# Part of an elementwise add moves from GpSimd to accumulating DMAs, and more chunk sums are formed

### What does this kernel compute?

```python
dg, db = conditions @ down_gamma, conditions @ down_beta
ug, ub = conditions @ up_gamma, conditions @ up_beta
w_down = down_project[None] * dg[:, None, :] + db[:, None, :]
act = relu(einsum('bsd,bdh->bsh', x, w_down))
w_up = up_project[None] * ug[:, None, :] + ub[:, None, :]
out = x + (einsum('bsh,bhd->bsd', act, w_up) + x)
```

### What does the change do?

Pairs 4 to 9 have their `ub` part added by three DMAs from GpSimd's queue with an adding write, SBUF to SBUF, two pairs each. Chunk sums are now formed for groups 0 to 7 rather than 1 to 5. Pair 15's `ub` part is scaled by ScalarE like the others, and VectorE adds it in SBUF after `2x`. `ub_part` has a slot for each pair. `up_project` is loaded from SyncE's queue, after the second group of x, and no longer from ScalarE's. The order of work changes on all engines.

```diff
-UB_SLOTS = 8
-SUMMED = (1, 2, 3, 4, 5)
-BY_DVE = (15,)
-BY_POOL = tuple(n for n in range(NP) if n not in BY_DVE)
+UB_SLOTS = NP
+BY_DMA = {4: 2, 6: 2, 8: 2}
+SUMMED = (0, 1, 2, 3, 4, 5, 6, 7)
...
                 if g == 1:
                     sp.dma_start(up_cond[:, 0, :], up_gamma).then_inc(up_gamma_in, 16)
+                    for j in range(2):
+                        sp.dma_start(up_sb[j * H:(j + 1) * H, 0:D], up_project).then_inc(up_in, 16)
...
-                sp.wait_ge(out_ready, FIRST[g + 1])
+                if FIRST[g] in BY_DMA:
+                    sp.wait_ge(accumulated[FIRST[g]], 16)
+                else:
+                    sp.wait_ge(out_ready, by_pool.index(FIRST[g + 1] - 1) + 1)
...
+            def accumulate_ub(n):
+                pairs = BY_DMA[n]
+                pool.wait_ge(resid_ready, n + pairs)
+                pool.wait_ge(ub_part_ready, 2 * (n + pairs))
+                pool.dma_start(out_sb[:, tiles_of(n, pairs), :],
+                               ub_part[:, n:n + pairs].rearrange("p n j d -> p (n j) d"),
+                               accum_op=ALU.add).then_inc(accumulated[n], 16)
...
+            add_ub(0)
+            add_chunks(6)
+            add_down(5)
             add_ub(1)
+            add_chunks(7)
+            add_down(6)
             add_ub(2)
-            add_down(5)
+            accumulate_ub(4)
+            add_down(7)
             add_ub(3)
-            add_ub(4)
-            add_down(6)
-            add_ub(5)
-            add_ub(6)
-            add_down(7)
-            add_ub(7)
-            add_ub(8)
+            accumulate_ub(6)
             add_down(8)
-            add_ub(9)
+            accumulate_ub(8)
+            add_down(9)
             add_ub(10)
-            add_down(9)
+            add_ub(11)
             add_down(10)
-            add_ub(11)
...
             def scale_ub(n):
                 act_e.wait_ge(act_sum_ready, n + 1)
-                i = BY_POOL.index(n)
-                if i == 0:
+                if n == 0:
                     act_e.wait_ge(ub_ready, 1)
-                if i >= UB_SLOTS:
-                    act_e.wait_ge(out_ready, i - UB_SLOTS + 1)
...
             def add_ub(n):
-                dve.wait_ge(act_sum_ready, n + 1)
-                if n in SUM_FIRST:
-                    dve.wait_ge(ug_part_ready, n + 1)
-                for j in range(2):
-                    nc.vector.scalar_tensor_tensor(out=up_home(n)[:, j, 0:D], in0=ub[:, :],
-                                                   scalar=act_sum[:, n, j:j + 1], in1=up_home(n)[:, j, 0:D],
-                                                   op0=ALU.mult, op1=ALU.add).then_inc(ub_added, 1)
+                dve.wait_ge(resid_ready, n + 1)
+                dve.wait_ge(ub_part_ready, 2 * (n + 1))
+                tiles = tiles_of(n, 1)
+                nc.vector.tensor_tensor(out_sb[:, tiles, :], out_sb[:, tiles, :], ub_part[:, n],
+                                        ALU.add).then_inc(ub_added, 1)
...
             multiply_ug(15)
-            add_x(14)
+            add_x(15)
             add_ub(15)
-            add_x(15)
```

More of the change, by code:

```diff
@@ L113, in adapter_kernel @@
         out_ready = sem("out_ready")
+        accumulated = {n: sem(f"accumulated{n}") for n in BY_DMA}
         block = ctx.enter_context(nc.Block())
@@ L121, in adapter_kernel @@
         condT_batches = condT[:, :, 0]
+        by_pool = [n for n in range(NP) if not any(q <= n < q + BY_DMA[q] for q in BY_DMA)]
         @block.sync
@@ L158, in add_ub @@
                 pool.wait_ge(resid_ready, n + 1)
-                pool.wait_ge(ub_part_ready, 2 * (BY_POOL.index(n) + 1))
+                pool.wait_ge(ub_part_ready, 2 * (n + 1))
                 tiles = tiles_of(n, 1)
-                nc.gpsimd.tensor_tensor(out_sb[:, tiles, :], out_sb[:, tiles, :], ub_part[:, BY_POOL.index(n) % UB_SLOTS],
+                nc.gpsimd.tensor_tensor(out_sb[:, tiles, :], out_sb[:, tiles, :], ub_part[:, n],
                                         ALU.add).then_inc(out_ready, 1)
+            def accumulate_ub(n):
[5 more added lines that the diff above has]
+                               accum_op=ALU.add).then_inc(accumulated[n], 16)
             def add_chunks(g):
@@ L170, in add_chunks @@
                                         xT[:, g % 2, cols:2 * cols], ALU.add).then_inc(chunk_sum_ready, 1)
+            add_chunks(0)
             add_chunks(1)
@@ L177, in _ @@
             add_down(2)
-            add_ub(0)
             add_chunks(4)
@@ L209, in _ @@
             nc.scalar.activation(table_warm[:, :], ones[:, 0:1], ACT.Copy).then_inc(table_ready, 1)
-            for j in range(2):
-                act_e.dma_start(up_sb[j * H:(j + 1) * H, 0:D], up_project).then_inc(up_in, 16)
             def move_xT(g):
@@ L237, in scale_ub @@
                 act_e.wait_ge(act_sum_ready, n + 1)
-                i = BY_POOL.index(n)
-                if i == 0:
+                if n == 0:
                     act_e.wait_ge(ub_ready, 1)
-                if i >= UB_SLOTS:
-                    act_e.wait_ge(out_ready, i - UB_SLOTS + 1)
                 for j in range(2):
-                    nc.scalar.activation(ub_part[:, i % UB_SLOTS, j, :], ub[:, :], ACT.Copy,
+                    nc.scalar.activation(ub_part[:, n, j, :], ub[:, :], ACT.Copy,
                                          scale=act_sum[:, n, j:j + 1]).then_inc(ub_part_ready, 1)
@@ L250, in _ @@
             move_xT(2)
+            move_sum(0)
             relu(1)
-            move_sum(0)
             move_xT(3)
@@ L267, in _ @@
             move_sum(4)
-            scale_ub(4)
             move_sum(5)
@@ L271, in _ @@
             relu(5)
+            scale_ub(4)
+            move_sum(6)
             scale_ub(5)
-            move_sum(6)
             move_sum(7)
+            move_xT(8)
+            relu(6)
             scale_ub(6)
-            relu(6)
-            move_xT(8)
+            move_sum(8)
+            move_xT(9)
+            move_sum(9)
             scale_ub(7)
-            move_sum(8)
-            move_sum(9)
+            relu(7)
             scale_ub(8)
-            relu(7)
+            move_sum(10)
             scale_ub(9)
-            move_xT(9)
-            move_sum(10)
+            scale_ub(10)
             move_sum(11)
+            relu(8)
             move_xT(10)
-            scale_ub(10)
-            relu(8)
+            relu(9)
+            move_sum(12)
             scale_ub(11)
-            move_sum(12)
+            scale_ub(12)
             move_sum(13)
-            relu(9)
-            scale_ub(12)
             move_sum(14)
+            scale_ub(13)
             relu(10)
-            scale_ub(13)
+            scale_ub(14)
             move_sum(15)
-            scale_ub(14)
-            act_e.wait_ge(resid_ready, NP)
+            scale_ub(15)
+            act_e.wait_ge(ub_added, 1)
             act_e.dma_start(out_rows[:, tiles_of(LAST, 1), :], out_sb[:, tiles_of(LAST, 1), :]).then_inc(out_done, 16)
@@ L348, in add_x @@
                 dve.wait_ge(act_sum_ready, n + 1)
-                if n in BY_DVE:
-                    dve.wait_ge(ub_added, 2 * (BY_DVE.index(n) + 1))
-                elif n in SUM_FIRST:
+                if n in SUM_FIRST:
                     dve.wait_ge(ug_part_ready, n + 1)
@@ L358, in add_ub @@
             def add_ub(n):
-                dve.wait_ge(act_sum_ready, n + 1)
-                if n in SUM_FIRST:
-                    dve.wait_ge(ug_part_ready, n + 1)
-                for j in range(2):
-                    nc.vector.scalar_tensor_tensor(out=up_home(n)[:, j, 0:D], in0=ub[:, :],
-                                                   scalar=act_sum[:, n, j:j + 1], in1=up_home(n)[:, j, 0:D],
-                                                   op0=ALU.mult, op1=ALU.add).then_inc(ub_added, 1)
-            move_ug()
+                dve.wait_ge(resid_ready, n + 1)
[3 more added lines that the diff above has]
+                                        ALU.add).then_inc(ub_added, 1)
             scale_down(0)
             scale_down(1)
+            move_ug()
+            multiply_ug(0)
             move_ub()
-            multiply_ug(0)
             scale_down(2)
@@ L378, in _ @@
             scale_down(4)
+            multiply_ug(3)
             add_x(2)
-            multiply_ug(3)
             add_x(3)
@@ L383, in _ @@
             multiply_ug(4)
+            multiply_ug(5)
             add_x(4)
-            multiply_ug(5)
             add_x(5)
@@ L388, in _ @@
             multiply_ug(6)
+            add_x(6)
             multiply_ug(7)
-            add_x(6)
             add_x(7)
@@ L393, in _ @@
             multiply_ug(8)
+            add_x(8)
             multiply_ug(9)
-            add_x(8)
+            scale_down(8)
             add_x(9)
-            scale_down(8)
             multiply_ug(10)
+            scale_down(9)
+            add_x(10)
             multiply_ug(11)
-            add_x(10)
-            scale_down(9)
             add_x(11)
```

(22 more changed lines are left out.)

### Where does the old version spend its time?

One profiled execution on the slowest core, in us unless ns is written; L12 is line 12 of the kernel. 1 busy time (PEld: TensorE's weight loads), 2 busy tenths in 40 slices (PEclk: granted clock), 3 DMA queues, 4 the chain that ended last, 5 costly groups with the idle time before them and its releaser, 6 DMA issues.

```text
span 41.8 us, 1098 instructions
## 1 busy us (share of the span) xinstructions
PE 33.3 (80%) x373; PEld 23.3 (56%) x373; DVE 28.4 (68%) x52; ACT 27.2 (65%) x70; POOL 30.1 (72%) x37
## 2 busy tenths in 40 slices
PE   0999979999999999999999999999999766000000
PEld 0997765858868649658756756548795322000000
DVE  2000240744974969998899997799999899998100
ACT  0192415056999969997994999798699499900000
POOL 3200000677399999999999999999999999999000
PEclk9999999999999999999999999999999999999755
DMA  0297999999999998104544304802900920844991
GB/s 0 37 288 173 349 236 273 392 353 376 380 368 408 408 398 310 49 16 163 188 151 163 104 8 176 325 0 94 404 12 20 408 90 0 333 176 176 372 392 63
DMA packets 4262, 9.02 MB, mean 216 GB/s; under 512 B 992, under 2 KB 1440, under 8 KB 4256
## 3 DMA queue, kind: packets, MB, share of 16 engines
q1 hardware_dynamic: 3728, 8.49, 55.0%
q10 hardware_dynamic: 528, 0.46, 3.7%
HBM read 4.75 MB, written 4.19 MB: 214 GB/s over the span
## 4 chain that ended last, share of the span: by engine, by line
PE 73%; DVE 9%; issue 7%; ACT 2%; DVEq 0%
PE down_ps L470 20%; PE up_ps L507 17%; PE down_ps L483 13%; PE xT_ps L453 12%; PE down_ps L419 7%; DVE out_sb L354 5%; DVE down_ps L363 2%; DVE up_ps L344 2%; PE up_ps L437 2%; PE up_ps L441 2%; ACT xT L218 1%; PE up_ps L424 1%; ACT act_sum L234 0%; DVE warm_sb L305 0%; DVE xT_ps L344 0%
## 5 line engine op out<-in xcount | busy, mean ns | idle before, releaser
L161 POOL TENSOR_TENSOR out_sb<-out_sb,ub_part 128x512 f32<-128x512 f32 x15 | 18.9, 1274 | 0.2
L244 ACT ACTIVATE ub_part<-ub,act_sum 128x256 f32<-128x256 f32 x30 | 13.5, 501 | 0.1
L344 DVE TENSOR_TENSOR up_ps<-up_ps,ug 128x512 f32<-128x512 f32 x14 | 9.5, 697 | 2.4 <-ACT act_sum L234 2.1
L218 ACT ACTIVATE xT<-xT_ps 128x512 f32<-128x512 f32 (+1 forms) x11 | 8.6, 785 | 3.0 <-PE xT_ps L453 2.7
L354 DVE SCALAR_TENSOR_TENSOR out_sb<-x_sb,up_ps 128x512 f32<-128x512 f32 x14 | 9.4, 681 | 0.3
L169 POOL TENSOR_TENSOR chunk_sum<-xT 128x256 f32<-128x256 f32 (+1 forms) x5 | 4.7, 947 | 6.7 <-ACT xT L218 6.7
L470 PE MATMUL down_ps<-xT,dp_sb 128*64 128x128 f32 (+1 forms) x88 | 9.3, 331 | 0.2 <-ACT xT L218 0.2
L507 PE MATMUL up_ps<-up_sb,act 64*128 64x257 f32 x56 | 8.9, 413 | 0.0
L154 POOL TENSOR_TENSOR down_sum<-scaled 128x128 f32<-128x128 f32 (+1 forms) x11 | 6.3, 579 | 0.8 <-DVE scaled L324 0.6
L453 PE MATMUL xT_ps<-ident,x_sb 64*128 64x64 f32 x128 | 6.5, 232 | 0.0
L453 PEld LDWEIGHTS xT_ps<-ident,x_sb 64*128 64x128 f32 x128 | 5.6, 143 | 1.6 <-issue 1.1
(11 more groups left out here) (34 smaller groups left out, 16.0 us busy)
## 6 DMA issues: line engine op xcount, KB each, us to landing
x_sb<-in_x SPq DMA_DIRECT2D x5, 512.0 KB, 7.3
out<-out_sb SPq DMA_DIRECT2D x5, 512.0 KB, 2.8
x_sb<-in_x SPq DMA_DIRECT2D x6, 256.0 KB, 4.3
out<-out_sb SPq DMA_DIRECT2D x5, 256.0 KB, 2.0
out<-out_sb ACTq DMA_DIRECT2D x1, 256.0 KB, 2.6
up_sb<-in_L_cond_up_project ACTq DMA_DIRECT2D x2, 64.0 KB, 3.6
up_cond<-in_L_cond_up_gamma SPq DMA_DIRECT2D x1, 128.0 KB, 3.9
up_cond<-in_L_cond_up_beta SPq DMA_DIRECT2D x1, 128.0 KB, 4.0
```

The lines of the kernel that those rows point to most:

```text
L161: nc.gpsimd.tensor_tensor(out_sb[:, tiles, :], out_sb[:, tiles, :], ub_part[:, BY_POOL.index(n) % UB_SLOTS], ALU.add).then_inc(out_ready, 1)
L218: nc.scalar.activation(xT[:, g % 2, 0:2 * cols].rearrange("d (m r p) -> d r m p", r=2, p=HALF), xT_ps[:, :, 0:cols].rearrange("d r (m p) - ...
L244: nc.scalar.activation(ub_part[:, i % UB_SLOTS, j, :], ub[:, :], ACT.Copy, scale=act_sum[:, n, j:j + 1]).then_inc(ub_part_ready, 1)
L344: nc.vector.tensor_tensor(block_ps, block_ps, ug[:, :].unsqueeze(1).to_broadcast([P, 2, D]), ALU.mult).then_inc(ug_part_ready, 1)
```

### What were the times without the change?

| | before |
|---|---|
| median of three runs | 45.56 us |
| the runs | 45.79, 45.56, 43.81 us |
| profiled execution, its own time | 43.61 us |
| its span | 41.8 us |
| TensorE busy | 33.3 us, 80% of the span |
| VectorE busy | 28.4 us, 68% |
| ScalarE busy | 27.2 us, 65% |
| GpSimd busy | 30.1 us, 72% |
| moved by DMA | 9.02 MB, mean 216 GB/s |

### Did it help?

New time over old: 1.116, so slower.

The changed kernel is slower: 49.29 us median of four runs (48.71 to 49.57) against 44.69 us of before (43.75 to 45.79), a ratio of 1.116 with a 95% interval of 1.100 to 1.133. In some runs the same eight matmuls near 6 us took 1.12 us and not 0.66 us: ratios and differences of time here leave these slow runs out and compare each kernel's fastest (48.71 and 49.04 us of the changed kernel), and of the four profiles that fell in slow runs (the plain copy, the store order, the load put back, GpSimd's adds) only DMA rows are read, and one wait that a fast profile shows too.

The account below looks back on a forecast made before the run. TensorE was taken to bind until about 32 us, then VectorE; savings of 0.86, perhaps 0.3 and 0.2 us gave 1.35 us, counted as 1.0 us for VectorE's little idle time: 43.7 us, range 42.3 to 45.5 us.

Parts of the forecast that it names:

- TensorE binds until 32 us, VectorE from there to the end: Where the change acts: matmuls on TensorE bound until about 32 us, then VectorE's adds to the last store.
- Two chunk sums save 0.86 us of row sums: Groups six and seven: row sums take 0.43 us each with a chunk sum instead of 0.86 us, saving 0.86 us.
- The last add takes 0.7 us: At the end, two adds of 0.89 us together become one add of 0.7 us, saving 0.2 us.
- GpSimd is 1.5 us lighter, an issue costs 1 us: GpSimd loses adds of 7.6 us, gains chunk sums and three DMA issues of 1 us each: about 1.5 us lighter.
- An adding DMA lands in about 6 us, the third near 34 us, and the stores still drain: GpSimd's accumulating DMAs: the third, issued near 28 us, lands near 34 us; SyncE's stores behind drain before the last.
- The other way: Accumulating DMAs take 10 us or more, stores wait until 38 us: about 46.8 us; slower by over 2% had chance 0.22.

Follow-up runs that it names:

- the plain copy: Changed kernel with GpSimd's three DMAs copying the ub part over the output rows instead of adding; 46.86 us median, ratio to before 1.051.
- the store order: Changed kernel with SyncE's queue storing group 6 last, after groups 7, 8 and 9; 49.02 us median, ratio to before 1.104.
- the load put back: Changed kernel with the load of up_project back on ScalarE's queue; 48.58 us median, ratio to before 1.077.
- GpSimd's adds: Changed kernel with GpSimd adding pairs 4 to 9 itself, no adding DMAs, group 3's store waiting for six adds; 49.82 us median, no ratio.

### Why was the prediction wrong?

It forecast 43.7 us, about 1 us less than before, and the time rose to 49.29 us. The main cause is the three adding DMAs. They move 1.57 MB at about 190 GB/s, half the rate of the stores by themselves (393 GB/s from 41 to 45 us), so they take 8.4 us of all 16 DMA engines, in the very stretch from 26.5 to 40.6 us in which the stores must leave. All engines are done at 40.2 us, 1.4 us later than before, but 1.75 MB of stores behind the third adding DMA run on to the end of the span at 47.2 us. With these three DMAs alone put into the kernel before, the time rose by 6.4% (5.7 to 7.1%), 2.8 us, though the engines finished within 0.2 us of before; with the same DMAs copying instead of adding, the changed kernel's loss fell from 11.6% to 5.1%, and its two fastest runs were 2.6 us shorter.

Point by point:

- *TensorE binds until 32 us, VectorE from there to the end.* True of before. The change moved the bound elsewhere: the DMA engines' share went from 0.35 to 1.04 between 30 and 35 us. The prediction priced engines and took the DMA engines' room for granted.
- *Two chunk sums save 0.86 us of row sums.* Right: 0.43 us each instead of 0.86 us. It was given back: the transposes of the fifth group of x began 1.4 us later, as that x came later.
- *The load of `up_project`.* It had no term in the sum. Its two issues take 1.16 us in SyncE's queue and put the third group of x back by 1.0 us; x for the fifth group then landed at 12.5 us. With the load put back alone, it landed near 11.2 us and the ratio fell from 1.116 to 1.077 (1.052 to 1.102), some 1.5 us. This is likely the second cause; its interval touches that of the changed kernel (1.100 to 1.133).
- *The last add takes 0.7 us.* It took 1.17 us, as it seems to have waited for GpSimd's last add (last section); the expected 0.2 us became a loss of 0.3 us against the old pair of 0.89 us.
- *GpSimd is 1.5 us lighter, an issue costs 1 us.* Right: 30.1 us busy became 28.6 us, and an issue took 0.96 us. But it didn't set the end.
- *An adding DMA lands in about 6 us, the third near 34 us, and the stores still drain.* This is the step that failed. The third was issued at 31.59 us, not near 28 us, at the end after a wait of 0.50 us for ScalarE's `ub` part, and it landed after 9.0 us, at 40.6 us, where the first had taken 5.4 us: of the 6.6 us that it came late, 3.6 us are the issue and 3.0 us the landing. The landing time of one DMA was taken as its cost; what counts is its share of the engines' time: 8.4 us of it added to a stretch that also had to carry most of the stores. That an earlier landing is not enough shows in the kernel before with these DMAs alone: there the third landed at 36.2 us, and the time still rose by 2.8 us. The Trainium skill, page "DMA: Bandwidth & Descriptors", section "Issuing engines are not separate DMA queues", says that DMAs started by ScalarE, SyncE or GpSimd end up on the same 16 engines and interleave; the trace agrees, with a DMA share of 1.02 to 1.06 from 28 to 36 us, packets of both queues in it, and 512 KB stores that land in 4.8 and 6.4 us instead of 2.8 us.
- *The other way: the third lands at 38 us, 1.75 MB drain after it, 46.8 us.* The mechanism came about, but slower by over 2% had been given a chance of only 0.22. The third landed another 2.6 us later, at 40.6 us, and that is about what 46.8 us lacks of the measured 49.29 us.
- *The order of GpSimd's adds.* Not in the sum either: its first four `ub` adds moved back, and the first store leaves at 20.0 us instead of 13.6 us, while the DMA engines run at a share of 0.19 from 20 to 24 us. The 2.6 us of adding instead of copying and the 1.5 us of the load make 4.1 of the 5.1 us between the fastest runs of both kernels, if they add up, which no run shows. The rest may lie in this order, or in the traffic of the three DMAs that copying has too; neither was tried alone.

Storing the group that waits for the third adding DMA last changed next to nothing (ratio 1.104 against 1.116, the intervals overlap): the queue's order was only where the shortage of DMA time showed. Giving the six adds back to GpSimd left the kernel at 48.1 us or more, as the ReLU then waited over 6 us for GpSimd; what the rest of the change is worth with a better order was not found out.

### What carries over to other kernels?

Price a DMA by the time it takes of all DMA engines, not by its own landing, and lay that over the stretch in which it runs: an add moved to DMA is free only where the stores and loads leave that much room. Ahead of a saturated load phase, a small load in the same queue costs its issue time to everything behind it. And an engine relieved of work gives nothing where another engine feeds it: look at who waits for it at the end.

### What did the runs show of the hardware that was not expected?

Adding took twice the DMA time of copying: the same 432 packets of 1.57 MB took 8.4 us of the 16 engines with an adding write and 4.0 us without.

VectorE's last add, both inputs in SBUF, ran against GpSimd's last add, also in SBUF. In the changed kernel it started at 39.04 us, GpSimd ended at 39.65 us and VectorE at 40.21 us, 0.56 us after that. With GpSimd doing all other adds and the load of `up_project` put back it started at 42.71 us, GpSimd ended at 42.92 us and VectorE, after only 0.75 us, at 43.46 us, 0.54 us later. So it seems to have waited for GpSimd to finish each time. The Trainium skill, page "SBUF — State Buffer", section "SBUF: two separate sides", says that a VectorE operation with two SBUF inputs and a GpSimd operation that reads SBUF shut each other out of a shared port for a whole instruction; both traces agree with it, by the 0.56 and 0.54 us, though no run took the overlap away alone.
